# A feature-interaction tower: the last tile gathers pairs of features for half of its samples, and half of its Gram product runs earlier

### What is the reference?

```python
e = stack([tbl_i[ids[:, i]] for i in range(26)], axis=1)          # [512, 26, 128]
combined = concatenate([dense[:, None, :], e], axis=1)            # [512, 27, 128]
inter = einsum("bfd,bgd->bfg", combined, combined)                # a 27 x 27 Gram matrix per sample
iu, ju = triu_indices(27, k=1)
h = concatenate([dense, inter[:, iu, ju], dense], axis=1)         # [512, 607]
h = maximum(h @ W_top1 + b_top1, 0)                               # layer 1, 512 wide
h = maximum(h @ W_top2 + b_top2, 0)                               # layer 2, 256 wide
y = h @ W_top3                                                    # [512, 1]
```

### What does the change do?

In tiles 0 to 2 a gather still fetches one feature of 128 samples. In tile 3 a gather fetches two features of 64 samples: partitions 0 to 63 hold the first feature, 64 to 127 the second, so both must come from one tensor. For this the host gives the kernel the 17 gathered tables one behind the other (`stack`), the ids in the new order and each table's first row (`cells`); VectorE adds the two to get row numbers. Sixteen such gathers (`DUOS` = 8 for each half of the samples) and one single feature of all 128 samples between them make 17, as before. Turns come in six groups in place of five. The Gram parts 0 to 3 of tile 3 (the first half of the samples) now stand among layers 1 and 2 of tile 2, and wait for the first nine gathers only; parts 4 to 7 stand where all eight stood. The dense part of tile 3's layer 1 (`layer1_dense`) moves from among the Gram parts to before the turn of group 4. Of the matmuls on zeros, the run of 36 becomes 20 and the run of 12 becomes 16.

```diff
+HALF = SLOTS // 2
+LAST = FIRST_GATHERED[-1]
+DUOS = (NT - LAST) // 2
+GROUPS.append([range(a, b) for a, b in ((0, 4), (4, DUOS), (DUOS, DUOS + 1), (DUOS + 1, DUOS + 5), (DUOS + 5, 2 * DUOS),
+                                        (2 * DUOS, 2 * DUOS + 1))])
+LAST_HALF_GROUPS = 3, 6
...
-KEEP_WARM = 24, 36, 3, 12
+KEEP_WARM = 24, 20, 3, 16
...
-BY_VECTOR = [("group", 3, 1), ("group", 3, 3)]
+BY_VECTOR = [("group", 3, 1), ("group", 3, 3), ("group", 3, 5)]
...
+def of_last(n):
+    half, duo = (0, n) if n < DUOS else (1, n - DUOS - 1)
+    return (None, LAST + 2 * DUOS) if n == DUOS else (half, LAST + 2 * duo)
...
             load_hot(2)
+            sp.dma_start(cell[:, :, :], cells).then_inc(s_cell, 16)
...
-            for t in range(T):
+            for t in range(T - 1):
...
+            pool.wait_ge(s_row, 1)
+            for g, group in enumerate(GROUPS[T - 1]):
+                for n in group:
+                    pool.indirect_dma_start(
+                        rows[:, ROW0[T - 1] + LAST + n, :], None, stack,
+                        bass.IndirectOffsetOnAxis(ap=row[:, n : n + 1], axis=0),
+                    ).then_inc(s_rows[T - 1][g], 16)
...
+                if t == T - 1:
+                    half, f = of_last(GROUPS[t][g][0])
+                    if half is not None:
+                        size = 2 * len(GROUPS[t][g])
+                        dst = xt[:, t, :, 1 + f : 1 + f + size].rearrange("d (q s) f -> d f q s", s=SLOTS)
+                        src = bank[:, 0 : size * P // 2].rearrange("d (f q s) -> d f q s", f=size, s=HALF)
+                        return copy(dst[:, :, :, half * HALF : (half + 1) * HALF], src)
+                    return copy(xt[:, t, :, 1 + f], bank[:, 0:P])
...
             pairs_out(2)
+            copy_here("group", 3, 2)
             relu(2, range(N1))
-            copy_here("group", 3, 2)
             copy_here("group", 3, 4)
...
+            dve.wait_ge(s_cell, 16)
+            nc.vector.tensor_add(row[:, :], cell[:, 0, :], cell[:, 1, :]).then_inc(s_row, 1)
...
+                if t == T - 1:
+                    if part % (GRAM_PARTS // 2) == 0:
+                        features_copied(t, LAST_HALF_GROUPS[part // (GRAM_PARTS // 2)])
+                elif part == 0:
+                    features_copied(t, len(GROUPS[t]))
...
             turn_all_pairs(2)
+            turn_group(3, 2)
             layer1_first(2)
+            gram(3, 0)
+            gram(3, 1)
             layer1_others(2)
             layer2_bias(2)
+            gram(3, 2)
             for k in range(N1):
                 layer2(2, k)
+                if k == 1:
+                    gram(3, 3)
             keep_warm(p_hot, KEEP_WARM[3], P)
-            turn_group(3, 2)
             turn_group(3, 3)
+            layer1_dense(T - 1)
             turn_group(3, 4)
-
-            for part in range(GRAM_PARTS):
+            turn_group(3, 5)
+
+            for part in range(GRAM_PARTS // 2, GRAM_PARTS):
                 gram(T - 1, part)
-                if 3 <= part < 3 + N1:
-                    layer1_dense(T - 1, [part - 3])
             layer2_bias(T - 1)
```

More of the change, by code:

```diff
@@ L40 @@
 ROWS = sum(NT - first for first in FIRST_GATHERED)
-GROUPS = [[range(a, min(a + 4, NT)) for a in range(first, NT, 4)] for first in FIRST_GATHERED]
+GROUPS = [[range(a, min(a + 4, NT)) for a in range(first, NT, 4)] for first in FIRST_GATHERED[:-1]]
+HALF = SLOTS // 2
+LAST = FIRST_GATHERED[-1]
+DUOS = (NT - LAST) // 2
+assert LAST + 2 * DUOS + 1 == NT
+GROUPS.append([range(a, b) for a, b in ((0, 4), (4, DUOS), (DUOS, DUOS + 1), (DUOS + 1, DUOS + 5), (DUOS + 5, 2 * DUOS),
+                                        (2 * DUOS, 2 * DUOS + 1))])
+LAST_HALF_GROUPS = 3, 6
 SHIFTS = (F - 1) // 2
@@ L66 @@
 ITEMS += [("group", 1, 0), ("group", 1, 1), ("group", 1, 2), ("hot", 7), ("group", 1, 3), ("group", 1, 4)]
-ITEMS += [("hot", 8)] + [("group", 2, g) for g in range(5)] + [("group", 3, g) for g in range(5)]
+ITEMS += [("hot", 8)] + [("group", t, g) for t in (2, 3) for g in range(len(GROUPS[t]))]
 BANKS, _turned = [], 0
@@ L116, in pair_rows, with build @@
     return rows
-def build(nc, dense, ids, hot_ids, hot_rows, tables, w1, w2, b2, w3, packed, out, ids_half):
+def build(nc, dense, ids, cells, stack, hot_ids, hot_rows, tables, w1, w2, b2, w3, packed, out, ids_half):
     fp32, bf16, fp16, i32 = mybir.dt.float32, mybir.dt.bfloat16, mybir.dt.float16, mybir.dt.int32
@@ L140, in build @@
         idx = sb("idx", [P, T, NT], i32)
+        cell = sb("cell", [P, 2, 2 * DUOS + 1], i32)
+        row = sb("row", [P, 2 * DUOS + 1], i32)
         dense_rows = sb("dense_rows", [P, T, D])
@@ L189, in build @@
         s_ids = sem("s_ids")
+        s_cell = sem("s_cell")
+        s_row = sem("s_row")
         s_hot_row = sem("s_hot_row")
@@ L516, in _ @@
             copy_here("group", 3, 3)
+            copy_here("group", 3, 5)
             turn_gram(3)
@@ L543, in bank_free, with features_copied @@
                     pe.wait_ge(s_dve if vector else s_act, copies(last, vector))
-            def features_copied(t):
-                n = max(n for n, x in enumerate(ITEMS) if x[0] == "group" and x[1] == t or x[0] == "hot" and HOT_FROM[x[1]] <= t)
+            def features_copied(t, groups):
+                n = max(n for n, x in enumerate(ITEMS) if x[0] == "group" and x[1] == t and x[2] < groups
+                        or x[0] == "hot" and HOT_FROM[x[1]] <= t)
                 pe.wait_ge(s_act, copies(n, False))
@@ L596, in turn_group @@
                 for m, j in enumerate(GROUPS[t][g]):
-                    last = nc.tensor.transpose(p_items[BANKS[n]][:, m * P : (m + 1) * P], rows[:, ROW0[t] + j, :], eye)
+                    last = nc.tensor.transpose(p_items[BANKS[n]][:, m * P : (m + 1) * P], rows[:, ROW0[t] + j + (LAST if t == T - 1 else 0), :], eye)
                 through(last, "group", t, g)
             def gram(t, part):
+                if t == T - 1:
[3 more added lines that the diff above has]
+                    features_copied(t, len(GROUPS[t]))
                 if part == 0:
-                    features_copied(t)
                     if t:
@@ L810 @@
     order = list(range(D)) + list(range(w1.shape[0] - D, w1.shape[0])) + pair_rows()
+    ids = np.asarray(inputs["ids"])
+    base = dict(zip(TABLES[LAST:], np.cumsum([0] + [VOCAB[i] for i in TABLES[LAST:]])))
+    slots = np.arange(P).reshape(4, 2, HALF).transpose(1, 0, 2).reshape(2, P // 2)
+    cells = np.zeros((P, 2, 2 * DUOS + 1), np.int32)
+    for n in range(2 * DUOS + 1):
+        half, j = of_last(n)
+        for side in range(2):
+            table = TABLES[j if half is None else j + side]
+            samples = np.arange(side * P // 2, (side + 1) * P // 2) if half is None else slots[half]
+            cells[side * P // 2 : (side + 1) * P // 2, 0, n] = ids[(T - 1) * P + samples, table]
+            cells[side * P // 2 : (side + 1) * P // 2, 1, n] = base[table]
+    stack = given("stack", np.concatenate([np.asarray(inputs[f"tbl_{i}"]) for i in TABLES[LAST:]]))
+    tables = [given(f"table{i}", inputs[f"tbl_{i}"]) for i in range(NT)]
     rows = np.arange(HOT_ROWS, dtype=np.float32).reshape(HP, HR)
@@ L815 @@
         given("dense", inputs["r_dense_features"]),
-        given("ids_", np.asarray(inputs["ids"])[:, TABLES]),
-        given("hot_ids", np.asarray(inputs["ids"])[:, HOT_TABLES].T),
+        given("ids_", ids[:, TABLES]),
+        given("cells", cells),
+        stack,
+        given("hot_ids", ids[:, HOT_TABLES].T),
         given("hot_rows", rows),
-        [given(f"table{i}", inputs[f"tbl_{i}"]) for i in range(NT)],
+        tables,
         given("w1", w1[order]),
```

### Where does the old version spend its time?

The page is one execution under the profiler, slowest core; times in us unless marked ns, Lnnn a source line. Parts: engine busy times, 40 slices in busy tenths (PEclk is TensorE's granted clock), DMA queues, the critical chain, the costliest instruction groups (busy, mean ns, idle before and its releaser), DMA issues.

```text
span 114.5 us, 3587 instructions
## 1 busy us (share of the span) xinstructions
PE 103.7 (91%) x1587; PEld 67.7 (59%) x1587; DVE 59.4 (52%) x146; ACT 40.5 (35%) x59; POOL 71.5 (62%) x76
## 2 busy tenths in 40 slices
PE   5999999999999999599799999999995899598890
PEld 1334445454544544376589668885674888374770
DVE  3599999999989986786500006100207202403322
ACT  0600407070907070646736507764023212501320
POOL 0777777777777776887767777777776774000000
PEclk9999999999999999999999999999999999999999
DMA  2889999999999999411212221211221121000000
GB/s 57 240 224 168 259 296 255 292 226 216 188 183 193 193 239 185 120 49 44 53 52 53 67 52 46 72 49 46 67 57 47 52 72 46 0 6 6 0 0 0
DMA packets 7019, 12.79 MB, mean 112 GB/s; under 512 B 2315, under 2 KB 3603, under 8 KB 7004
## 3 DMA queue, kind: packets, MB, share of 16 engines
q1 hardware_dynamic: 4264, 7.62, 29.2%
q0 software_dynamic: 2304, 4.72, 17.2%
q10 hardware_dynamic: 436, 0.22, 0.8%
HBM read 12.55 MB, written 0.01 MB: 110 GB/s over the span
## 4 chain that ended last, share of the span: by engine, by line
POOL 53%; PE 18%; issue 18%; DMA 5%; ACT 2%; POOLq 1%; DVE 1%; ACTq 0%
POOL rows L294 53%; PE p_h L648 4%; PE p_h L684 3%; DMA rows<-table,idx 3%; PE p_gram L611 3%; PE p_hot L690 2%; DMA idx<-ids_ 2%; ACT xt L307 1%; PE p_tr L597 1%; PE p_hot L648 1%; POOLq L124 1%; PE p_h L676 1%; PE p_hot L630 1%; PE p_h L630 1%; PE p_tr L690 1%
## 5 line engine op out<-in xcount | busy, mean ns | idle before, releaser
L294 POOL DMA_INDIRECT rows<-table,idx x72 | 71.3, 990 | 24.2 <-issue 21.6
L307 ACT COPY xt<-p_tr 128x512 f32<-128x512 f32 (+2 forms) x18 | 19.7, 1093 | 18.6 <-PE p_tr L597 18.5
L486 DVE SCALAR_TENSOR_TENSOR weighted<-p_h,w3s 128x256 f32<-128x256 f32 x4 | 1.7, 425 | 31.0 <-PE p_h L684 31.0
L430 DVE TENSOR_SCALAR onehot<-idb,hot_row 125x512 bf16<-125x512 f16 x56 | 17.6, 382 | 0.1
L611 PE MATMUL p_gram<-xt 128*27 128x27 f32 x1024 | 13.5, 191 | 1.4 <-issue 0.9
L611 PEld LDWEIGHTS p_gram<-xt 128*27 128x27 f32 x1024 | 10.3, 105 | 7.4 <-issue 5.7
L597 PE MATMUL p_tr<-small,rows 128*128 128x128 f32 x72 | 11.2, 275 | 2.3 <-DMA rows<-table,idx 1.4
L474 DVE STREAM_TRANSPOSE zs<-p_gram 128x864 f32<-128x864 f32 (+4 forms) x10 | 6.4, 687 | 11.7 <-PE p_gram L611 11.7
L648 PE MATMUL p_h<-pairs,w1s 117*128 117x128 f32 x84 | 11.2, 280 | 0.8 <-ACT pairs L394 0.4
L309 ACT COPY xt<-p_hot 128x512 f32<-128x512 f32 (+1 forms) x5 | 5.4, 1083 | 17.7 <-PE p_hot L575 17.7
L648 PEld LDWEIGHTS p_h<-pairs,w1s 117*128 117x128 f32 x84 | 10.1, 192 | 1.5 <-ACT pairs L348 0.7
(11 more groups left out here) (65 smaller groups left out, 98.4 us busy)
## 6 DMA issues: line engine op xcount, KB each, us to landing
raw<-table SPq DMA_DIRECT2D x8, 448.0 KB
rows<-table,idx POOLq DMA_INDIRECT x72, 4.2
w1s<-w SPq DMA_DIRECT2D x3, 234.0 KB
idb<-ids_half SPq DMA_DIRECT2D x2, 256.0 KB, 8.8
w1s<-w SPq DMA_DIRECT2D x1, 512.0 KB, 11.0
w2s<-w SPq DMA_DIRECT2D x1, 512.0 KB, 12.2
raw<-table SPq DMA_DIRECT2D x2, 224.0 KB
raw<-table SPq DMA_DIRECT2D x8, 52.0 KB
```

Of the source, the lines that this page charges most:

```text
L294: pool.indirect_dma_start(rows[:, ROW0[t] + j, :], None, tables[TABLES[j]], bass.IndirectOffsetOnAxis(ap=idx[:, t, j : j + 1], axis=0),).t ...
L307: return copy(dst, bank[:, 0 : size * P].rearrange("d (f b) -> d f b", f=size))
L430: nc.vector.tensor_scalar(onehot[i % 2][:, k, cols], idb[0:HP, i, cols], hot_row[:, k : k + 1], None, ALU.is_equal).then_inc(s_onehot, 1)
```

### How long did it take before?

| what | us |
|---|---|
| time, median of 3 runs (lowest to highest) | 117.18 (116.61 to 117.28) |
| time of the profiled execution | 116.29 |
| its span | 114.5 |
| TensorE busy, share of the span | 103.7, 91% |
| GpSimd busy, share of the span | 71.5, 62% |
| VectorE busy, ScalarE busy | 59.4, 40.5 |
| GpSimd's last of the 72 gathers begins at | 94.97 |
| VectorE begins to read the last tile's Gram product at | 104.86 |
| chain that ended last: GpSimd's gathers, TensorE, issue, DMA | 53%, 18%, 18%, 5% |

### Did it help?

Faster: a run takes 3.2% less time than it did.

The changed kernel takes 113.78 us (median of 4 runs, 112.62 to 114.76) against 117.23 us beside it; the ratio is 0.9684, 95% interval 0.9602 to 0.9767, so 3.2% faster (2.9% by the two medians). The ratios leave out runs that were disturbed or in which TensorE's granted clock had fallen; where a kernel's own work makes the clock fall, the median of all its runs is given too, and is the number to read. The forecast was 116.0 us, 115.1 to 117.1: the direction was right, the size was not.

A forecast was written before the change was run, and what follows sets the result against it. Gathers pace the kernel until about 87.5 us, then TensorE's fixed order to the Gram product's end; 0.7 + 1.3 - 1.2 - 0.3 + 0.35 + 0.2 = about 1.1 us saved, predicting 116.0 us, range 115.1 to 117.1.

The forecast's parts named there:

- wait for ScalarE's copy: Second half of the Gram product waits for ScalarE's copy of group 4, plus two hand-overs: about 1.2 us given back.
- fewer zeros before the pairs, four more later: Sixteen of 36 matmuls on zeros removed before tile 2's pairs, 0.9 us; four added later, 0.2 us; net 0.7 us.
- standing still before the last turn and the product: TensorE no longer idles 0.82 us before the last turn and 0.50 us before the Gram product: 1.3 us gained.
- one turn moved into a wait for the pairs: The turn of group 2 fills a wait for the pairs: 0.2 us gained.
- to and fro between Gram parts and layers: TensorE's switching between Gram parts and layer matmuls costs perhaps 0.3 us.
- the stop inside the product: TensorE's 0.69 us wait for nothing visible inside the Gram product may stay or go; half counted, 0.35 us gained.
- dense outputs in one piece: Dense part of layer 1 moves ahead of the last turns to fill TensorE's idle time; no term for its own cost.
- TensorE's fixed order sets the time: GpSimd's gathers pace the kernel until about 87.5 us; from there to the Gram product's end, near 104.8, TensorE's order does.
- The strongest way to the other side: Stacked-table gathers take say 0.1 us longer each, last landing moves 1.7 us, a longer TensorE stop adds: about 118.2 us.

### Why the forecast had the direction right and the size wrong

The forecast was 1.1 us faster; 3.4 us were measured (117.23 to 113.78 us), 3.1 us on a second occasion by the ratio 0.9734. In the two profiled executions the last tile's Gram product is ready 2.53 us earlier, and everything behind it takes the same 9.6 us.

**The main cause.** TensorE stands at one fixed count of its instructions, inside the last Gram product, when it comes there fast. In the kernel before that cost 0.69 us. The change moves half of the product ahead, among the layers of tile 2, so that slower work lies in front of that count and there is no stop. This early half is also what lets the other pieces pay: without it the kernel is slower than before. Shown by these kernels:

- With the early half of the product put back and all else of the change kept, the kernel took 117.6 us, against 116.56 us for the kernel before and 113.91 us for a changed kernel that differs only in its counts of zeros. In its product TensorE worked 2.62 us and stood 2.44 us. The product was ready 1.4 us later than in the changed kernel, and behind it the granted clock was 0.50 (1.2 GHz) for most of the tail, which took 12.4 us in place of 9.6.
- With the old gathers, the shorter runs of zeros and the dense part of layer 1 moved out of the product, the stop was 2.38 us and the kernel took 117.35 us, with the clock fallen in 9 of 14 runs (0.9 us faster than before where it stayed up). So grouping the dense part hardly pays by itself: 1.68 us of it left the product, and the stop grew by 1.69 us.
- With the early half put back and ten slow matmuls on zeros between the parts, the stop vanished, and the product still took 5.5 us, against 5.06 us with the stop. The kernel took 116.65 us, as much as the kernel before (116.29 us).
- In all four kernels with a stop it begins after 1483 matmuls and 1484 weight loads from the start (1482 and 1483 in one), which is another place of the product in each. The changed kernel passes the same count at 101.64 us and does not stand.

That the wait is for instructions is inferred, since no record names it: the stop keeps to a count of instructions and not to a piece of work; a 16 KB transfer on the queue of kind "instruction" comes 2.6 to 2.8 us before work resumes in all four; it comes 5.75 us before TensorE is at that count in the changed kernel; and work that needs few instructions takes the place of the stop. By the Trainium skill, "Runtime: NRT & Kernel Launch", section "Instruction fetch mechanics", the engine's instructions are refilled in 16 KiB blocks and the cost of crossing into the next is mostly hidden; the size agrees with the transfers here, but "mostly hidden" does not hold for this product, where a crossing costs 0.69 to 2.44 us.

**Where the sum went wrong.** The path was right: from the pairs of tile 2 on, TensorE's fixed order sets the time. The sizes were not. The step that failed most is that the sum had no term for the dense outputs, as if they cost the same wherever they stand: it lacked 0.78 us. The wait for ScalarE's copy was put at 1.2 us and came to 0.63, and the stop was counted half, 0.35 us, where all of its 0.69 us went.

| term of the sum | forecast, us | measured in the profiles, us |
|---|---|---|
| fewer zeros before the pairs, four more later | 0.9 - 0.2 = 0.7 | 0.76 - 0.22 = 0.54 |
| standing still before the last turn and the product, less the wait for ScalarE's copy | 1.3 - 1.2 = 0.1 | 1.32 - 0.63 = 0.69 |
| one turn moved into a wait for the pairs | 0.2 | 0.1 |
| to and fro between Gram parts and layers | -0.3 | -0.34 |
| the stop inside the product | 0.35 | 0.69 |
| dense outputs in one piece | not in the sum | 0.78 |
| sum | 1.05 | 2.5, against 2.53 seen |

**Point by point.**

1. *From 87.5 us TensorE's fixed order sets the time, not the gathers.* Right: in the changed kernel the chain through the end holds no gather from there on; the last gather begins at 94.29 us, and the last turn at about 100.0 us.
2. *The cut of the zeros brings 0.9 - 0.2 = 0.7 us.* Near in the profile, in part by luck: of the 0.76 us by which the pairs are turned earlier, the changed kernel with the old counts still has 0.36 us, since in these executions TensorE did not stand for the eighth gather's rows, as it did for 1.36 us before. Alone in the kernel before the cut measured 0.65 us (0.2 to 1.1). What it is worth with the rest of the change stays open: some 0.2 us by the medians of different occasions, 0.7 to 1.3 us by the ratios.
3. *The standing still before the last turn and the product, 1.3 us, goes; 1.2 us comes back as the wait for ScalarE's copy.* Mis-sized. TensorE's idle time there fell from 0.82 + 0.50 = 1.32 us, as read, to 0.63 us. The copy takes 0.89 us, as counted (three quarters of 1.17). The two hand-overs around it are short (0.02 and 0.04 us in the chain), and TensorE fills part of the wait with the last turn, which the forecast left out.
4. *Going to and fro costs 0.3 us, and a turn in the wait for the pairs brings 0.2 us.* Measured 0.34 us lost (6.63 against 6.29 us) and some 0.1 us gained (the turns after layer 2 take 1.10 in place of 1.22 us): right in size.
5. *The dense part moves, with no term in the sum.* This step failed. Inside the product each output costs 0.42 us, in one piece 0.225 us: 1.68 against 0.90 us, 0.78 us that the sum lacked. The same eight matmuls in one piece could be seen in the kernel before, in the layers of tile 1 (1.06 us on the timeline, where each of the four in the product has 0.49 us).
6. *The stop of 0.69 us may stay or go, counted half.* It went, so 0.34 us more. That it could grow was named only in passing, as part of the way to the slower side; what the sum did not see is that a denser product makes it grow. With 256 Gram matmuls left together it is 2.4 us, with the fallen clock on top in most runs.

The profiled execution before was also among the quicker ones (116.29 us where the median was 117.23), which hid a further 0.9 us; on the second occasion the medians lay 2.65 us apart. Where that comes from in single runs was not tried.

The strongest way to the other side was that gathers from the stacked tables would be slower. They are not: 0.94 us each and one every 1.25 us, as before. This is the page of the changed kernel, the gathers from single tables and those from the stack (busy time, mean ns of one, idle before):

```profile
L315 POOL DMA_INDIRECT rows<-table,idx x55 | 54.4, 988 | 19.2 <-issue 16.5
L322 POOL DMA_INDIRECT rows<-stack,row x17 | 16.1, 944 | 5.2 <-issue 5.2
```

The gathers of two features are thus only what makes the split possible: with them in place and the product left whole, the kernel took 117.6 us and nothing was gained.

### What carries over to other kernels?

An idle time that the profile puts down to "issue" inside a long run of very short matmuls is a term that grows when the run gets denser; look at what stands between the short matmuls before moving it away, and cut the run into pieces among slower work. Count the engine's instructions up to the stop in two variants of the kernel: if the count is the same while the work there differs, the stop belongs to the program's supply and not to that work. A small matmul squeezed between others of another shape can cost twice what it costs in a row (0.42 against 0.225 us), so read a moved piece's price from a place of the profile where it stands as it will stand. And when a sum has a term that "may stay or go", find out what sets it before counting it half.

### What did the runs show of the hardware?

- TensorE stands once it has begun 1483 matmuls and 1484 weight loads (1482 and 1483 in one kernel), whatever matmul comes next: for 0.69 and 0.78 us where four dense outputs stand among the Gram parts, for 2.38 and 2.44 us where 204 or 205 Gram matmuls of 27 columns and as many weight loads have run in 1.9 to 2.0 us. Work resumes 2.65 to 2.77 us after a 16 KB transfer on the instruction queue. Where that transfer came 5.75 us (half of the product moved ahead) or 3.2 us (ten matmuls of 512 columns put in) before TensorE was at this count, there was no stop. Why the transfer comes no earlier was not tried.
- After the stop of 2.44 us the granted clock was 0.52 from 103.5 to 104.0 us and 0.50 behind it, 1.2 in place of 2.4 GHz, and what follows the product took 2.8 us longer. The fall is not certain, nor bound to the stop: a run's mean clock was under 0.99 in 5 of 6 and 9 of 14 runs of the two kernels with a stop of 2.4 us, in 3 of 12 with the stop filled, in 4 of 40 of the kernel before and in 1 of 10 of the changed kernel. By the Trainium skill, "TensorE: Matmul & The Clock Gate", section "Part 1: The HAM clock gate (the "warmup" mystery)", how busy the engine has been sets its clock; the profiles agree, since with the stop filled by matmuls on zeros it stayed at 1.00 through the same stretch.
